# Keys and values of a padded attention made earlier, a tree attention with overlapped blocks, and a table of units with even places

**Trace summary.** The page is one execution under the profiler, slowest core; times in us unless marked ns, Lnnn a source line. Parts: engine busy times, 40 slices in busy tenths (PEclk is TensorE's granted clock), DMA queues, the critical chain, the costliest instruction groups (busy, mean ns, idle before and its releaser), DMA issues. The chain is left out here.

```text
span 1684.0 us, 29522 instructions
## 1 busy us (share of the span) xinstructions
PE 1450.1 (86%) x9881; PEld 1169.0 (69%) x9882; DVE 682.0 (41%) x1873; ACT 635.2 (38%) x1415; POOL 485.3 (29%) x545
## 2 busy tenths in 40 slices
PE   4999987999999999599996989956554897699598
PEld 3467766789999986466675889954453786566487
DVE  3455533300000006356651400027862453438676
ACT  2344442134444442145552344422221444334342
POOL 2455441022222210223321012214317634021330
PEclk8999996999999999779997999987856999999799
DMA  5800005445666643000002646530035873020000
GB/s 171 246 1 2 2 2 165 148 148 201 204 202 202 192 131 109 1 1 2 1 2 67 224 135 195 193 120 1 0 125 180 289 232 107 1 75 1 1 25 25
DMA packets 111835, 173.73 MB, mean 103 GB/s; under 512 B 20315, under 2 KB 88557, under 8 KB 111225
## 3 DMA queue, kind: packets, MB, share of 16 engines
q1 hardware_dynamic: 101567, 144.26, 27.3%
q0 software_dynamic: 10176, 28.24, 4.7%
HBM read 133.06 MB, written 39.35 MB: 102 GB/s over the span
## 5 line engine op out<-in xcount | busy, mean ns | idle before, releaser
L682 DVE TENSOR_REDUCE nmax<-ps 128x2 f32<-128x512 f32 (+1 forms) x256 | 146.6, 618 | 131.6 <-PE ps L860 74.1
L1355 ACT ACTIVATE kT<-ps,b_sb 128x128 f32<-128x128 f32 x312 | 114.6, 367 | 155.8 <-PE ps L1472 134.7
L642 ACT ACTIVATE wbuf<-ps 128x512 f32<-128x512 f32 (+1 forms) x256 | 124.4, 542 | 103.4 <-PE ps L883 103.3
L1472 PEld LDWEIGHTS ps<-qT,wbuf 128*128 128x128 f32 x1248 | 145.4, 192 | 3.9 <-issue 1.9
L1472 PE MATMUL ps<-qT,wbuf 128*128 128x128 f32 x1248 | 145.7, 276 | 1.7 <-issue 1.7
L1482 PE MATMUL ps<-L0f_second,kT 128*128 x624 | 141.2, 380 | 0.0
L269 POOL TENSOR_TENSOR sm<-sm,mhalf 128x4 f32<-128x4 f32 (+1 forms) x40 | 43.8, 1094 | 326.9 <-DVE sm L264 326.9
L1482 PEld LDWEIGHTS ps<-L0f_second,kT 128*128 128x128 f32 x624 | 115.8, 191 | 13.8
L883 PE MATMUL ps<-nmT_r,sel_r 32*128 32x256 f32 (+1 forms) x512 | 110.4, 428 | 0.0
L314 ACT ACTIVATE xnT<-ps 128x512 f32<-128x512 f32 (+1 forms) x64 | 37.1, 596 | 191.2 <-PE ps L310 96.7
L1302 POOL DMA_INDIRECT qT<-expert_rows,rowt x39 | 38.0, 974 | 159.2 <-PE ps L1461 106.5
(11 more groups left out here) (448 smaller groups left out, 3127.5 us busy)
## 6 DMA issues: line engine op xcount, KB each, us to landing
wbuf<-in_L_w SPq DMA_DIRECT2D x66, 1024.0 KB, 5.2
tree_rows<-rt SPq DMA_DIRECT2D x3, 3151.0 KB, 28.1
prob<-tree_rows SPq DMA_DIRECT2D x69, 137.0 KB
tree_outputs<-probT SPq DMA_DIRECT2D x69, 128.0 KB, 3.0
L0f_second<-in_L_w SPq DMA_DIRECT2D x8, 1024.0 KB, 6.0
ts<-in_L_b SPq DMA_DIRECT2D x58, 128.0 KB, 2.9
wbuf<-in_L_rec SPq DMA_DIRECT2D x3, 2048.0 KB, 11.9
expert_rows<-vbuf SPq DMA_DIRECT2D x2, 2048.0 KB, 13.1
```

The source lines that it names most:

```text
L642: act.activation(PT[:, k, :, q0:], ps[:, a_bank("ST", b, k), :].rearrange("p (h s) -> p h s", h=2)[:, :, q0:], ACT.Exp, scale=scale).then_ ...
L682: ins = dve.tensor_reduce(nmax[:, b % 2, qt, h:h + 2], bank[:, :, 0:keys(qt)], AXX, ALU.max, negate=True)
L1355: act.activation(hs[:, f, :], hidden(f), func, bias=b1_sb[:, v, f:f + 1]).then_inc(h_in, 1)
L1472: ins = pe.matmul(hidden(f), first[v][:, kk, f * P:(f + 1) * P], xgT[:, kk, :], start=(kk == 0), stop=(kk == KD - 1))
```

**Starting point.**

| | us |
|---|---|
| median of 3 runs | 1685.0 |
| lowest, highest | 1682.37, 1685.67 |
| the profiled execution | 1685.78 |
| its span | 1684.0 |
| TensorE busy in it | 1450.1 (86%) |
| VectorE, ScalarE, GpSimd busy | 682.0, 635.2, 485.3 |
| mean granted clock of TensorE | 0.916 |

**Reference program.**

```python
x = x + tanh(g_xattn[i]) * xattn_i(layernorm(x), ctx, ctx)
x = x + tanh(g_ffn[i])   * ffn_i(layernorm(x))
```

```python
q = Q @ Wq + bq; k = K @ Wk + bk; v = V @ Wv + bv      # K and V are ctx
scores = where(pad_mask == 0, -1e9, q @ k.T * scale)
out = layernorm((softmax(scores) @ v) @ Wo + bo) * g0 + beta0
```

```python
q = tree_q(x); k = tree_k(x); v = tree_v(x)
out = softmax(q @ k.T * scale) @ v                     # per sequence of 256
```

**Change tried.** There are three parts.

*The table of units* (both phases with heads). Every small step now stands in an even unit; K1 and Q1 share the unit of K0 and Q0, TOK1 that of TOK0; NMT, BACK and WO go one unit ahead. Only these numbers change, the work is the same. The order of the small steps within a unit is that of the code: K, Q, NMT, V, AV, TOK, BACK, WO, LNT.

*Keys and values of the padded attention* are made in the trees' phase, in front of the ring: Wv is turned behind the node matmuls, and behind the counting TensorE makes Wv Wo, and then for each of the four blocks values (banks 0 and 1, evicted to `wbuf[:, 2]`) and keys (banks 2 and 3, evicted over the block's part of `ctxT`, which nothing reads afterwards). The mask's transfer of 1 MB is issued behind the ring's. The padded attention keeps only its queries; `scores` reads the keys from `ctxT` and `attend` the values from `wbuf[:, 2]`; `project` runs two blocks ahead.

*The trees' attention* has its own banks for each stage (rows 0 and 1, scores 2 and 3, turned weights and norm_T 4 and 5, attend 6 and 7), and the next block's rows, scores and maxima are issued before the present one is finished.

The core of the diff:

```diff
             UNITS, LAG = 8, 10
-            AT = {"K0": -6, "K1": -5, "Q0": -4, "Q1": -3, "NMT": 9, "V": 12, "AV0": 16, "AV1": 20,
-                  "TOK0": 22, "TOK1": 23, "BACK": 25, "WO": 27, "LNT": 32}
+            AT = {"K0": -6, "K1": -6, "Q0": -4, "Q1": -4, "NMT": 8, "V": 12, "AV0": 16, "AV1": 20,
+                  "TOK0": 22, "TOK1": 22, "BACK": 24, "WO": 26, "LNT": 32}
```

VectorE in the trees' attention:

```diff
+                    def maxima(blk):
+                        for u in range(2):
+                            dve.wait_ge(s_full, blk * 2 + (u + 1))
+                            wait(dve, e_in, blk * 2 - 1 + u)
+                            dve.tensor_reduce(negmax[:, u, :, 0], ps[:, 2 + u, :].rearrange("p (q k) -> p q k", q=2), AXX, ALU.max, negate=True).then_inc(maxed, 1)
+                    maxima(0)
                     for blk in range(NB):
...
+                        if blk + 1 < NB:
+                            maxima(blk + 1)
                         dve.wait_ge(o_in, blk * 2 + 2)
```

ScalarE there:

```diff
+                    for i in range(2):
+                        rows_in(0, i)
                     for blk in range(NB):
...
+                        for u in range(2):
+                            exponentials(blk, u)
+                            if blk + 1 < NB:
+                                rows_in(blk + 1, u)
+                        turned(blk)
                         if blk:
                             norm_T(blk - 1)
```

TensorE in the trees, behind the counting, in front of the ring, and in the attention:

```diff
+                    for d in range(KD):
+                        for m in range(KD):
+                            ins = pe.matmul(ps[:, 4, d * D:(d + 1) * D], wvT[:, m, d * P:(d + 1) * P], wo3[:, m, :], start=(m == 0), stop=(m == KD - 1))
+                    ins.then_inc(w_full, 1)
+                    pe.wait_ge(r_in, NT // 2)
+                    pe.wait_ge(w_in, 2)
+                    for blk in range(NB):
+                        for u in range(2):
+                            if blk:
+                                pe.wait_ge(kv_in, blk * 4 - 4 + u + 1)
+                            for t in range(2):
+                                i = blk * 4 + 2 * u + t
+                                for k in range(KD):
+                                    ins = pe.matmul(ps[:, u, t * D:(t + 1) * D], ctxT[:, k, i * P:(i + 1) * P], wvo[:, k, :],
+                                                    start=(k == 0), stop=(k == KD - 1))
+                            ins.then_inc(kv_full, 1)
+                        for m in range(KD):
+                            if blk:
+                                pe.wait_ge(kv_in, blk * 4 - 2 + m + 1)
+                            for k in range(KD):
+                                ins = pe.matmul(ps[:, 2 + m, :], wk3[:, k, m * P:(m + 1) * P], ctxT[:, k, blk * BLK:(blk + 1) * BLK],
+                                                start=(k == 0), stop=(k == KD - 1))
+                            ins.then_inc(kv_full, 1)
...
                     pe.wait_ge(leafm_in, 1)
+                    pe.wait_ge(kv_in, 4 * NB)
...
+                    turn_rows(0)
+                    scores(0)
                     for blk in range(NB):
+                        if blk + 1 < NB:
+                            turn_rows(blk + 1)
+                        turn(blk)
                         pe.wait_ge(got_v[blk], 64)
+                        attend(blk)
+                        if blk + 1 < NB:
+                            scores(blk + 1)
                         if blk:
                             norm_T(blk - 1)
                     norm_T(NB - 1)
```

TensorE in the padded attention:

```diff
+                    project(0)
...
+                    scores(0)
+                    project(1)
                     pe.wait_ge(scaled, 2)
-                    values(0, 1)
                     for blk in range(NB):
-                        more = blk + 1 < NB
-                        scores(blk)
-                        if more:
-                            project(blk + 1)
-                            values(blk + 1, 0)
                         turn(blk)
-                        if more:
-                            values(blk + 1, 1)
                         attend(blk)
+                        if blk + 1 < NB:
+                            scores(blk + 1)
                         if blk:
                             norm_T(blk - 1)
+                        if blk + 2 < NB:
+                            project(blk + 2)
                     norm_T(NB - 1)
```

ScalarE in the padded attention:

```diff
                     queries(0)
+                    queries(1)
+                    act.wait_ge(pads, 1)
                     for blk in range(NB):
+                        for u in range(2):
+                            exponentials(blk, u)
                         turned(blk)
                         if blk:
                             norm_T(blk - 1)
+                        if blk + 2 < NB:
+                            queries(blk + 2)
                         high(blk)
```

201 lines of the change are left out of this document (92 added, 109 removed).

**Outcome.** New time over old: 0.9871, so faster.

| | before | changed |
|---|---|---|
| median of the first runs, us | 1683.68 (4) | 1665.12 (4), from 1657.15 to 1670.74 |
| ratio, with its 95% interval | | 0.9871 [0.9831, 0.9911] |
| median of a second set, beside the experiments | 1682.37 (9) | 1662.93 (4), 0.9882 [0.9864, 0.9899] |
| profiled execution, its span | 1685.78, 1684.0 | 1670.74, 1669.0 |

A forecast was written before the change was run, and what follows sets the result against it. TensorE was taken to bound layer 1's heads, with waits or idle stretches in the trees' stages; -9 - 1 + 0.8 - 2.1 - 11.2 - 13.6 = -36.1 gave 1649 us, own range 1640 to 1661, 8-of-10 range 1637 to 1672.

The forecast's parts named there:

- (1): Rival: both heads phases give their gain back, heads 1 at 0 to +5, heads 0 at +6; 1660 to 1670; chance 0.17.
- (4): Rival: trees' and padded attention keep their periods, only projections go: -3 for -11.2, -8 for -13.6; 1663 us; chance 0.08.
- Heads 1, -9: Layer 1's attention with heads: fewer mode changes on TensorE outweigh a new wait at NMT; -9 us, ends -21 and +5.
- Heads 0, -1: Layer 0's attention with heads: no mode saving, a small NMT wait, a shorter end; -1 us, ends -3 and +6.
- +0.4 a batch: Layer 0's heads: TensorE's wait at NMT's new place for VectorE's halves; eight batches +3 us.
- The block in front of the ring hidden: Keys, values and Wv Wo, 31.4 us, fit TensorE's idle 34.43 us before the trees' ring; no cost, 0 to 2 spare.
- The warm ring, -2.1: Trees' ring: with TensorE warm, its first four steps take 6.1 us for 8.17; -2.1 us, ends -2.5 and 0.
- The trees' attention, -11.2: Overlapped blocks: -6.6 up to outputs(1), -5.6 over two blocks of 9.9 us each, 1 back; ends -8 and -13.
- this anchor stays where it is: Trees' attention: block 0's result on VectorE stays at 1425.74, after GpSimd's gathers; outputs(1) then at 1427.1, -6.6 us.
- The padded attention, -13.6: Padded attention without keys and values: -7.8 before scores(0), -4.0 to outputs(0), -1.8 over three periods; ends -17 and -8.
- (2): Rival: keys and values before the ring run at the lower clock or start late, ring 28 us late; 1679; chance 0.09.
- (3): Rival: gaps at NMT pull TensorE's clock down in the heads; about 1800 us, a quarter 1725; chance 0.04.

The follow-up runs named there:

- the inserted set of matmuls: Kernel with the new table in layer 1 alone, plus 8 unused values matmuls in the idle stretch before the ring: 1653.35 us, 0.9817 to the kernel before.
- The last two orders: New table in layer 1 alone, with norm_T ahead of the scores (1654.91 us), then also turned weights and statistics earlier (1652.77 us).

**Why the prediction was right, and where it was wrong.**

The time fell into the range because its slow side had been set for the rivals (1) and (4), parts of which came, and not because the forecast held: half of the 36 us came, and both medians lie above the forecast's own range of 1640 to 1661.

- **Heads 1, -9: right** (-9.8; -9.7 with the table alone), and the working holds too. Per 16 units the gains, -5.0 in the sum, came as -5.2, each near its term. The loss came as +3.3 for +3.4, but not where I put it: 0.8 is the wait at NMT, and 2.5 are stalls within the pairs of units, which I had at nothing. VectorE's lateness costs as much as I put, but most of it is paid in a place that I had not looked at; that the two errors cancel is luck.
- **Heads 0, -1: wrong.** The step that failed is "+0.4 a batch": I read the wait at the new place from the trace of before, with TensorE's arrival there as it was, while the same table moves TOK1 away from in front of it. The wait measured 0.88 at 6 of 8 batches and 1.2 at the last; between fixed scores the table costs 5.3 us, 3.5 of them by NMT's place. Of the 3 us of shorter end, 0.7 showed. The upper end of +6 held. A further 7 us of the first profile are a start at half clock that came once in twelve profiles.
- **The block in front of the ring hidden: right** (4.3 us spare). **The warm ring, -2.1: wrong**, -0.4: I took the idle stretch as filled. What was left of it was enough for the lower clock, as the inserted set of matmuls shows by taking it away. The size was not far off: with the clock at 1.00 the whole ring took 2.6 us less.
- **The trees' attention, -11.2: wrong**, the largest miss: -2.4. The sentence "the chain of a block is what is left from scores to outputs, 7.5" leaves out TensorE's order. I made the period from the chain of one block and forgot to add what TensorE has to issue in it for three blocks: 10.7 us, of which only the idle 2.0 of 12.68 could ever go. Then ScalarE's stand at norm_T puts 1.3 and 0.9 us of waits back. The last two orders, with periods of 12.1 and 11.7 us, show both. The first step there (block 1 finished in GpSimd's stall) gave 4.1 of 6.6, and 1.1 of that is an earlier start of the attention: "this anchor stays where it is" failed, since block 0 came 4.2 us later. Its turned weights stand behind block 1's rows, and its scores ran at the lower clock, for which I had 1 us; at full clock the same code was 3.0 us faster.
- **The padded attention, -13.6: right, 2.2 us short** (-11.4). The two sizes that were off are both TensorE's clock, which the sum took as full: 1.7 us in attend(0), and project(0), which took 1.7 us more than before (in front of the scores 0.6 are missing). The 1.5 that I gave back for the exponentials behind queries(1) did not show: before, ScalarE already took them behind these queries, 7.7 us after scores(0), and now it is 7.8. The periods were as forecast.
- **Rivals.** (1), the heads give their gain back, is nearly what layer 0 does, by the wait and not by banks of scores; in layer 1 the banks do come free late (2.5 us per 16 units), but the gains are larger. (2) and (3) did not come: the granted clock is 1.00 in the steady part of both phases with heads, with a gap in each batch. (4) is half of what came: the trees' attention kept its period, the padded one did not.

**What to carry to other kernels.**

Before overlapping blocks, add up what the busiest in-order engine must issue in one period; the period can't go below that sum, however short the chain of one block becomes. Read each engine's order for a wait that stands in front of the work to be hastened (ScalarE at norm_T, the exponentials behind the queries): there the chain was longer than its steps. And where one table moves several steps, the wait at a new place has to be worked out with the others already moved; one table for two phases is worth trying in each alone. A step moved out of one wait can land in front of another, as NMT does here at either unit, so an experiment that moves it back prices both waits together.
